# Skip, residual and rounding rest of a gated cross-attention block handed to TensorE and ScalarE, its statistics and low weight parts placed anew

## The chip, the cores and the metric

One core of a Trainium2 chip runs one launch of the kernel. The metric is the device time of that launch in microseconds, the median of several executions. Every engine (TensorE, VectorE, ScalarE, GpSimd, and SyncE, which only issues transfers) takes its own instructions in order and waits on semaphores for the others. In the rows PE is TensorE's matmul, PEld its weight load, DVE VectorE, ACT ScalarE, POOL GpSimd and SP SyncE.

## The reference, cut to what matters

```python
# x (4, 256, 256), ctx (4, 256, 128); NS = 16 states, DI = 256 channels, L = 256 steps
xb = einsum('ed,bld->bel', in_proj_w, ctx)             # then a causal conv of 4 taps
u = silu(conv(xb) + conv_b)
x_dbl = einsum('ke,bel->bkl', x_proj_w, u)             # dt_lo (8), Bm (16), Cm (16)
delta = softplus(einsum('er,brl->bel', dt_proj_w, dt_lo) + dt_proj_b)
state = state * exp(delta * A) + (delta * u) * Bm      # a scan over L for each (channel, state)
y = sum_n state * Cm + D * u
x = x + tanh(g_xattn) * y * silu(layernorm(x))
h = silu(ln(x) @ w_gate) * (ln(x) @ w_up)              # ln(x) = layernorm(x), width 1024
h = keep the two of each four neighbours that are largest in magnitude
x = x + tanh(g_ffn) * (h @ w_down)
```

## The kernel before, in words

Time runs along the free dimension of the scan. A batch has 16 units of two states by 256 channels (128 partitions hold 64 channels of two states, two halves of 256 steps make 512 columns), so 64 units in all. For a unit ScalarE writes `decay` = exp(delta * A) to PSUM (two activations, a ring of N_DECAY = 3), VectorE makes `drive` = du * B (ring of 4) and scans decay and drive into `state` (ring of 4), GpSimd makes `prod` = state * C (ring of 6), and TensorE sums `prod` over the states with a 0/1 matrix into `y_ps`, three units later (SUM_LAG). Around the units stand, once per batch, steps of these names: `conv` (in projection and taps), `gate_in` (silu of the conv into `u`; for batch 1 also `z_gate`, the silu of normed x, of batches 0 and 1, with a table load on either side), `x_dbl` (ScalarE copies B and C rows to `bc_rows`, from where they go through DRAM to `bc_all`; VectorE copies `low`), `step` and `softplus`, `delta`, `spread` (du to `du_ps`), `context` and `shift` (statistics of x), `finish` (skip term and gate product into `mixed`), `residual`, `norm`, `normed` (second layernorm, transposed and split into a rounded part `xnt_hi` and its rest `xnt_lo`), `gate` and `up` (12 matmuls each, four steps of each per batch, three products of hi and lo parts), `silu`, `compare`, `sign` and `wins` (which two of four stay), `down`, `result`. `split_up` cuts each quarter of the two weight matrices into `up_hi` (ScalarE) and `up_lo` (VectorE for quarters 1 and 3, GpSimd for 0 and 2).

The order on each engine is a table, PLACED: a step's entry for an engine is a slot in units (T=22.6 stands behind unit 22 on TensorE), and slots above 64 only order what follows the last scan. An engine does not pass a step whose semaphore is missing. Two rules of the code matter here: a PSUM bank may be overwritten only after its last reader, and the step list ahead of the units is written out by hand in `order()`.

```python
AHEAD = ((1,), (1,), (1,), (1,), (1, 2), (2,), (), (1,))   # which drives stand before scan n
if n >= N_STATE: dve.wait_ge(prod_ready, n - N_STATE + 1)
if n >= N_DECAY: act.wait_ge(scanned, n - N_DECAY + 1)
```

## Time and profile before

| what | value |
|---|---|
| median of 3 runs | 220.44 us (220.29 to 224.34) |
| profiled execution | 221.87 us, span from first to last instruction 220.1 us |
| busy: TensorE, VectorE, ScalarE, GpSimd | 179.1, 178.5, 131.3, 128.3 us |
| mean granted TensorE clock | 0.887 of full |
| moved by DMA | 16.80 MB |

The span is that of the profiled execution; its own time is 1.8 us above its span and 1.4 us above the median. Busy times count overlapping work of one engine once. An engine that waits is idle, and the row of the instruction behind the wait names what released it.

### The profile page before, as it was taken

Reading aid. Unit: us, or ns where it says so; the run is one execution under the profiler, and the core shown is the slowest. Engines: PE = TensorE matmul, PEld = TensorE weight load, DVE = VectorE, ACT = ScalarE, POOL = GpSimd, SP = SyncE. Lnnn points to the kernel's source line nnn. Section 1 sums busy time; section 2 is a strip of 40 time slices with the busy share of each in tenths; the row PEclk is TensorE's granted clock in tenths of the full one; section 3 lists DMA queues with packets and bytes.
Section 4 is the critical chain, followed back from the end, with each engine's and each line's share of the span. In section 5 each row is a group of like instructions: output and inputs, shape, how many; then the busy total and the mean of one; then the engine's idle time right before and its main releaser. Section 6 shows DMA issues by size and latency. Waiting matters only on the chain. (4 is left out here: it accounts for less than half of the span.)

```text
span 220.1 us, 3279 instructions
## 1 busy us (share of the span) xinstructions
PE 179.1 (81%) x1086; PEld 126.8 (58%) x1086; DVE 178.5 (81%) x295; ACT 131.3 (60%) x248; POOL 128.3 (58%) x120
## 2 busy tenths in 40 slices
PE   8369645796574499996899999579999998999891
PEld 7235332453231269673567885535769865899681
DVE  0578999999999999799998997997989979333921
ACT  3575299958536928989956589757446970113300
POOL 2503466599978949989885994999544631100000
PEclk9856978599766599999999999955999999999998
DMA  5219994984089000300069610000001000010001
GB/s 142 87 57 242 299 404 156 211 171 97 6 182 203 0 0 22 78 0 0 2 147 214 151 23 0 0 1 0 4 0 48 3 0 0 0 51 0 1 0 51
DMA packets 7969, 16.80 MB, mean 76 GB/s; under 512 B 1160, under 2 KB 5776, under 8 KB 7184
## 3 DMA queue, kind: packets, MB, share of 16 engines
q1 hardware_dynamic: 7808, 16.57, 29.5%
q8 instruction: 9, 0.15, 0.3%
q14 instruction: 8, 0.07, 0.1%
q10 hardware_dynamic: 144, 0.02, 0.1%
HBM read 13.84 MB, written 1.18 MB: 68 GB/s over the span
## 5 line engine op out<-in xcount | busy, mean ns | idle before, releaser
L426 POOL TENSOR_TENSOR prod<-state,bc_all 128x512 f32<-128x512 f32 x64 | 82.7, 1306 | 28.8 <-DVE state L706 27.3
L706 DVE TENSOR_TENSOR_SCAN state<-decay,drive 128x512 f32<-128x512 f32 x64 | 77.5, 1214 | 0.2
L475 ACT ACTIVATE decay<-delta_d,a_neg 128x255 f32<-128x255 f32 x96 | 40.8, 467 | 10.9 <-DVE state L706 9.9
L812 PE MATMUL y_ps<-prod,gather 128*64 128x256 f32 x256 | 41.3, 430 | 6.7 <-POOL prod L426 6.6
L630 DVE TENSOR_TENSOR drive<-du_ps,bc_all 128x512 f32<-128x512 f32 x64 | 42.6, 678 | 1.2 <-PE du_ps L878 0.9
L917 PE MATMUL work<-xnt_lo,up_hi 128*128 128x256 f32 x120 | 35.5, 296 | 0.0
L917 PE MATMUL work<-xnt_hi,up_lo 128*128 128x256 f32 x120 | 33.9, 283 | 0.0
L917 PE MATMUL work<-xnt_hi,up_hi 128*128 128x256 f32 x120 | 33.9, 282 | 0.0
L812 PEld LDWEIGHTS y_ps<-prod,gather 128*64 128x64 f32 x256 | 16.6, 148 | 22.1 <-POOL prod L426 11.0
L917 PEld LDWEIGHTS work<-xnt_lo,up_hi 128*128 128x128 f32 x120 | 22.9, 191 | 5.0 <-issue 4.6
L917 PEld LDWEIGHTS work<-xnt_hi,up_lo 128*128 128x128 f32 x120 | 22.9, 191 | 0.0
L917 PEld LDWEIGHTS work<-xnt_hi,up_hi 128*128 128x128 f32 x120 | 22.9, 191 | 0.0
L944 PE MATMUL work<-down_sb,h_kept 128*128 128x256 f32 x96 | 22.9, 387 | 0.0
L590 ACT ACTIVATE up_raw<-work 128x512 f32<-128x512 f32 x16 | 9.5, 596 | 18.1 <-PE work L917 17.9
L944 PEld LDWEIGHTS work<-down_sb,h_kept 128*128 128x128 f32 x96 | 17.5, 190 | 4.4 <-issue 1.9
L475 ACT ACTIVATE decay<-work,a_neg 128x255 f32<-128x255 f32 x32 | 12.5, 443 | 7.9 <-DVE state L706 6.6
L840 PE MATMUL work<-ctx_t,in_taps 128*128 128x256 f32 x48 | 14.4, 432 | 2.8 <-ACT sp_pos L543 2.8
L761 DVE TENSOR_TENSOR h<-up_raw,work 128x512 f32<-128x512 f32 x14 | 9.4, 678 | 8.6 <-PE work L917 3.9
L448 POOL TENSOR_TENSOR leads<-up_raw 128x768 f32<-128x768 f32 (+2 forms) x12 | 15.0, 1280 | 1.8 <-ACT up_raw L608 1.8
L878 PE MATMUL du_ps<-du,ident 128*64 128x256 f32 x64 | 12.4, 508 | 3.2 <-DVE drive L630 3.2
L931 PE MATMUL work<-beats,plus_b 128*128 128x256 bf16 x48 | 9.6, 294 | 5.9 <-ACT beats L616 2.7
L840 PEld LDWEIGHTS work<-ctx_t,in_taps 128*128 128x128 f32 x48 | 9.2, 210 | 8.4 <-issue 4.2
(111 smaller groups left out, 260.0 us busy)
## 6 DMA issues: line engine op xcount, KB each, us to landing
bc_all<-bc_rows_dram SPq DMA_DIRECT2D x6, 1024.0 KB, 9.6
delta_d<-sp_abs SPq DMA_DIRECT2D x12, 128.0 KB, 2.4
x_sb<-in_x_dram SPq DMA_DIRECT2D x4, 256.0 KB, 12.4
bc_all<-bc_rows_dram SPq DMA_DIRECT2D x2, 512.0 KB, 10.0
up_raw<-in_w_gate_dram SPq DMA_DIRECT2D x1, 1024.0 KB, 12.5
up_raw<-in_w_up_dram SPq DMA_DIRECT2D x1, 1024.0 KB, 14.5
down_sb<-in_w_down_dram SPq DMA_DIRECT2D x1, 1024.0 KB, 16.8
bc_all<-bc_rows_dram SPq DMA_DIRECT2D x2, 384.0 KB, 6.9
```

The lines of the kernel that those rows point to most:

```text
L426: pool.tensor_tensor(prod[:, n % N_PROD], state[:, n % N_STATE], bc_all[:, b % 2, 1, step[2] % NH][:, None].broadcast_to([P, 2, L]), ALU.m ...
L448: pool.tensor_tensor(leads[:, at:at + m], h_abs[:, step[2], 0:m], h_abs[:, step[2], d:d + m], ALU.subtract).then_inc(leads_ready, 1)
L475: last = act.activation(decay[n % N_DECAY][:, r, 1:L], steps[:, 1:L], ACT.Exp, scale=a_neg[:, 2 * c + r, np:np + 1])
L590: act.activation(gate_s[:, i // 2, 2 * (i % 2):2 * (i % 2) + 2], bank[:], ACT.Silu if last else ACT.Copy).then_inc(gate_ready if last else ...
L630: dve.tensor_tensor(drive[:, n % N_DRIVE], du_ps[:], bc_all[:, b % 2, 0, np][:, None].broadcast_to([P, 2, L]), ALU.mult).then_inc(drive_re ...
L706: dve.tensor_tensor_scan(state[:, n % N_STATE].rearrange("p a t -> p (a t)"), decay[n % N_DECAY][:].rearrange("p a t -> p (a t)"), drive[: ...
L812: last = pe.matmul(y_ps[HALF * r:HALF * r + HALF, c], gather[:], prod[:, n % N_PROD, r], start=(np == 0), stop=(np == NH - 1), tile_positi ...
L840: last = pe.matmul(bank[:, c], in_taps[:, k, c * P:(c + 1) * P], ctx_t[:, b, k:k + L], start=(k == 0), stop=(k == TAPS - 1))
L878: last = pe.matmul(bank[HALF * half:HALF * half + HALF, r], ident[:, HALF * r:HALF * r + HALF], src[:, c], start=True, stop=True, tile_pos ...
L917: last = pe.matmul(bank[:, m], a[:, k, w, j, cols], x_[:, k], start=(t == 0), stop=(t == len(terms) - 1))
L931: last = pe.matmul(bank[:, m], sign[:], beats[:, c, at], start=(t == 0), stop=(t == 2))
L944: last = pe.matmul(bank[:, tt if one else 0], h_kept[:, c, j, tt * P:(tt + 1) * P], down_sb[:, c, j], start=(c == 0 and j == 0), stop=(c = ...
```

## The change

It rewrites the table PLACED, the hand written list in `order()`, and moves work:

- All four batches of x are loaded at the start (two on ScalarE's queue, two on SyncE's), before, one was. Their statistics (`stats`) are taken by VectorE in the front, before and behind the first `low` copy, with one `moments` step and one `shift` for all four.
- The softplus of batch 0: its positive part goes to ScalarE, and the half of channels c = 1 to GpSimd, behind the first three units' decays.
- The skip term is a matmul with a diagonal matrix, `skip_diag`, that opens each sum in `y_ps`; tanh(g_xattn) is folded into it and into the C columns of `xproj_t`. `finish` is then one product on VectorE; GpSimd's is gone.
- For batches 0 to 2 `residual` adds x on TensorE (four plain fp32 matmuls with the identity beside four that transpose), and ScalarE copies the bank to `x2`. Batch 3 keeps the add on VectorE.
- For batches 0 to 2 the rest of the rounding is made by TensorE (`rest`: transpose again, less `xnt_hi`), and ScalarE copies it to `xnt_lo`. Batch 3 keeps VectorE's subtraction.
- `low` of batches 1 to 3 is copied by ScalarE, `up_lo` is made by GpSimd alone, and `wins` of batches 0 and 1 takes two masks at once.

```diff
 PLACED = {
...
-    ("step", 1): dict(T=5.25), ("gate_in", 1): dict(A=3.6), ("x_dbl", 1): dict(T=5.05, V=5.4, A=4.35), ("bc", 1): dict(S=10),
...
+    ("split_up", 1): dict(A=9.5, G=11.3), ("step", 1): dict(T=8.45), ("gate_in", 1): dict(A=1.3),
...
 def order():
-    steps = [((T, A), ("load",)), ((G, V), ("masks",)), ((T, A, V), ("conv", 0)), ((A,), ("gate_in", 0)), ((T, A, V), ("x_dbl", 0)),
-             ((S,), ("bc", 0)), ((T,), ("step", 0)), ((A, V), ("softplus", 0)), ((A,), ("tables",)), ((G,), ("taps",)),
-             *(((T,), (kind, 0, 0)) for kind in ("spread_delta", "spread")), ((T,), ("spread_delta", 0, 1)),
-             ((S,), ("weights",)), ((A,), ("masks",)), ((A, V), ("ahead",))]
+    steps = [((T, A), ("load",)), ((G, V), ("masks",)), ((T, A, V), ("conv", 0)), ((G,), ("taps",)),
+             ((A,), ("gate_in", 0)), ((V,), ("stats", 0)), ((V,), ("stats", 1)), ((T, A, V), ("x_dbl", 0)), ((S,), ("bc", 0)), ((T,), ("step", 0)),
+             ((V,), ("stats", 2)), ((V,), ("stats", 3)), ((A, V), ("softplus", 0, 0)), ((A,), ("tables",)),
+             ((T,), ("spread_delta", 0, 0)), ((T,), ("spread", 0, 0)), ((G, V), ("moments",)), ((S,), ("weights",)),
+             ((A, V), ("ahead",)), ((A, G), ("softplus", 0, 1)), ((A,), ("masks",))]
...
-                "step": lambda: (pos_ready, C * (b + 1) if b else key[2] + 1), "residual": lambda: (x2_ready, C * (b + 1)),
+                "step": lambda: (pos_ready, C * (b + 1)), "residual": lambda: (x2_ready, C * (b + 1)),
...
-            sp.dma_start(x_sb[:, 0], x[0].rearrange("(c p) d -> p c d", p=P)).then_inc(x_loaded[0], 16)
+            for later in range(2, B):
+                sp.dma_start(x_sb[:, later], x[later].rearrange("(c p) d -> p c d", p=P)).then_inc(x_loaded[later], 16)
...
+                elif kind == "softplus" and b == 0:
+                    pool.wait_ge(du_ready, 1)
+                    pool.wait_ge(exp_ready, C)
+                    pool.tensor_scalar(sp_back[:, 1], sp_exp[:, 1], 1.0, 1.0, ALU.add, ALU.subtract).then_inc(back_ready, 1)
...
+                    pool.tensor_tensor(du[:, 1], delta[:, 1], u[:, 0, 1], ALU.mult).then_inc(du_ready, 1)
...
-                elif kind == "finish":
-                    n = C * b + step[2]
-                    pool.wait_ge(skip_added, n + 1)
-                    pool.wait_ge(z_ready, b + 1)
-                    pool.tensor_tensor(mixed[:, step[2]], mixed[:, step[2]], z_gate[:, b % 2, step[2]],
-                                       ALU.mult).then_inc(mixed_ready, 1)
...
+                    for first in range(2):
+                        act.dma_start(x_sb[:, first], x[first].rearrange("(c p) d -> p c d", p=P)).then_inc(x_loaded[first], 16)
...
+                    for c in range(C):
+                        act.activation(skip_diag[:, c], ident[:], ACT.Identity, scale=skip_g[:, c:c + 1]).then_inc(masks_cast, 1)
...
+                        act.activation(low[:, b % 2], bank[2 * NS:2 * NS + DR, 0], ACT.Copy).then_inc(low_ready, 1)
...
+                elif kind == "residual":
+                    bank = has(act, step)
+                    act.wait_ge(z_ready, b + 1)
+                    act.activation(x2[:, b], bank[:], ACT.Copy).then_inc(x2_ready, C)
...
+                elif kind == "rest":
+                    act.wait_ge(rest_ready, b + 1)
+                    act.activation(xnt_lo[:], work[BANK["normed", b][0]][:], ACT.Copy).then_inc(xnt_lo_ready, 1)
...
-                    dve.scalar_tensor_tensor(mixed[:, c], u[:, b % 3, c], skip_sb[:, c:c + 1], y_ps[:, c], ALU.mult,
-                                             ALU.add).then_inc(skip_added, 1)
+                        dve.wait_ge(rest_ready, b)
+                    dve.tensor_tensor(mixed[:, c], y_ps[:, c], z_gate[:, b % 2, c], ALU.mult).then_inc(mixed_ready, 1)
...
+                if np == 0:
+                    pe.wait_ge(masks_cast, 5)
+                    pe.wait_ge(u_ready, b + 1)
+                    pe.wait_ge(*((mixed_ready, C * b + c) if n else (pos_ready, C)))
+                    for r in range(2):
+                        pe.matmul(y_ps[HALF * r:HALF * r + HALF, c], skip_diag[:, c, HALF * r:HALF * r + HALF], u[:, b % 3, c],
+                                  start=True, stop=False, tile_position=(0, HALF * r))
...
-                            last = pe.transpose(bank[:, lt, c * P:(c + 1) * P], mixed[:, c, lt * P:(lt + 1) * P], ident[:])
+                            cols = slice(c * P, (c + 1) * P)
+                            last = pe.matmul(bank[:, lt, cols], mixed[:, c, lt * P:(lt + 1) * P], ident[:], start=True,
+                                             stop=(b == B - 1))
+                            if b < B - 1:
+                                last = pe.matmul(bank[:, lt, cols], ident[:], x_sb[:, b, lt, cols], start=False, stop=True)
...
+                elif kind == "rest":
+                    bank = work[BANK["normed", b][0]]
+                    pe.wait_ge(masks_cast, 5)
+                    pe.wait_ge(xnt_hi_ready, b + 1)
+                    for k in range(KB):
+                        for lt in range(C):
+                            cols = slice(lt * P, (lt + 1) * P)
+                            pe.matmul(bank[:, k, cols], xn[:, lt, k * P:(k + 1) * P], ident[:], start=True, stop=False)
+                            last = pe.matmul(bank[:, k, cols], minus_r[:], xnt_hi[:, k, cols], start=False, stop=True)
+                    last.then_inc(rest_ready, 1)
```

Three places of the new order. First ScalarE around the first units; before:

```order
L487 ACTIVATE minus_b<-ident 128x128
L475 ACTIVATE decay<-work,a_neg 128x255 x14
L497 ACT_TABLE_LOAD
L508 ACTIVATE u<-work,small_sb 128x256 x2
L457 ACTIVATE z_gate<-x_sb,shift,rstd 128x256 x4
L516 ACT_TABLE_LOAD
L475 ACTIVATE decay<-work,a_neg 128x255 x2
```

And now:

```order
L482 ACTIVATE decay<-work,a_neg 128x255 x6
L547 ACTIVATE sp_abs<-y_ps,small_sb 128x256
L549 ACTIVATE sp_exp<-sp_abs 128x256
L550 ACTIVATE sp_pos<-y_ps,small_sb 128x256
L552 ACTIVATE sp_ln<-sp_exp 128x256
L495 ACTIVATE plus_b<-ident 128x128
L496 ACTIVATE minus_b<-ident 128x128
L497 ACTIVATE minus_r<-ident 128x128
L500 ACTIVATE skip_diag<-ident,skip_g 128x128 x2
L482 ACTIVATE decay<-work,a_neg 128x255 x4
L510 ACT_TABLE_LOAD
L526 ACTIVATE u<-work,small_sb 128x256 x2
```

The decays of seven units stood ahead of `gate_in` of batch 1, now those of five; the second half of the softplus and five small matrices stand among them.

Second VectorE ahead of the first scan; before:

```order
L644 SCALAR_TENSOR_TENSOR u<-work,small_sb,u 128x253 x2
L664 COPY low<-work 8x256
L675 TENSOR_SCALAR sp_pos<-work,small_sb 128x256
L677 TENSOR_SCALAR sp_back<-sp_exp 128x256
L679 TENSOR_TENSOR sp_back<-sp_exp,sp_back 128x256
```

And now:

```order
L671 SCALAR_TENSOR_TENSOR u<-work,small_sb,u 128x253 x2
L677 BN_STATS stats<-x_sb 128x6 x2
L680 BN_AGGR moments<-stats 128x2 x2
L677 BN_STATS stats<-x_sb 128x6 x2
L680 BN_AGGR moments<-stats 128x2 x2
L691 COPY low<-work 8x256
L677 BN_STATS stats<-x_sb 128x6 x2
L680 BN_AGGR moments<-stats 128x2 x2
L677 BN_STATS stats<-x_sb 128x6 x2
L680 BN_AGGR moments<-stats 128x2 x2
L695 TENSOR_SCALAR sp_back<-sp_exp 128x256
```

The statistics of two batches stand ahead of the `low` copy and of two behind it.

Third the end of TensorE's list, behind the last of batch 3's gate and up matmuls (with names as above, `decay` being the bank that batch 3's down product borrows); before:

```order
L944 MATMUL decay<-down_sb,h_kept 128x256 x4
L931 MATMUL work<-beats,plus_b 128x256 x3
L931 MATMUL work<-beats,minus_b 128x256
L931 MATMUL work<-beats,plus_b 128x256 x2
L931 MATMUL work<-beats,minus_b 128x256 x2
L931 MATMUL work<-beats,plus_b 128x256
L931 MATMUL work<-beats,minus_b 128x256 x3
L944 MATMUL decay<-down_sb,h_kept 128x256 x12
```

And now:

```order
L984 MATMUL decay<-down_sb,h_kept 128x256 x8
L971 MATMUL work<-beats,plus_b 128x256 x3
L971 MATMUL work<-beats,minus_b 128x256
L971 MATMUL work<-beats,plus_b 128x256 x2
L971 MATMUL work<-beats,minus_b 128x256 x2
L971 MATMUL work<-beats,plus_b 128x256
L971 MATMUL work<-beats,minus_b 128x256 x3
L984 MATMUL decay<-down_sb,h_kept 128x256 x8
```

Four of the twelve last down matmuls moved ahead of the last twelve `wins`.

## Rows read from the trace of the kernel before

**Rows 1.** The page: busy time by engine, then VectorE in 40 slices

```profile
PE 179.1 (81%) x1086; PEld 126.8 (58%) x1086; DVE 178.5 (81%) x295; ACT 131.3 (60%) x248; POOL 128.3 (58%) x120
...
DVE  0578999999999999799998997997989979333921
```

**Rows 2.** Busy time by stretch from the first gate matmul to the last down

```profile
79.30:99.90 20.60, 20.60 (x150) 15.70 (x148) 19.08 (x29) 17.13 (x32) 17.79 (x15) 1.00 0.12 27
...
140.80:152.80 12.00, 7.94 (x33) 3.62 (x32) 10.54 (x18) 8.03 (x13) 12.00 (x12) 0.59 0.00 1
...
165.10:193.40 28.30, 27.34 (x195) 22.64 (x194) 22.24 (x40) 13.54 (x20) 9.64 (x9) 1.00 0.03 10
193.40:215.70 22.30, 21.44 (x153) 19.49 (x152) 9.94 (x20) 4.41 (x6) 0.00 (x0) 1.00 0.04 13
sum 136.40, PE 127.11 PEld 97.72 DVE 110.40 ACT 80.34 POOL 78.44; mean PE 15.89 PEld 12.21 DVE 13.80 ACT 10.04 POOL 9.81
```

**Rows 3.** Groups by form: busy us, mean ns of one, idle before

```profile
L668 DVE TENSOR_TENSOR up_lo<-up_raw,up_hi 128x1024 fp32r<-128x1024 f32 x2 | 3.2, 1599 | 0.0
...
L406 POOL TENSOR_TENSOR up_lo<-up_raw,up_hi 128x1024 fp32r<-128x1024 f32 x2 | 4.7, 2362 | 0.0
...
L728 DVE SCALAR_TENSOR_TENSOR x_sb<-work,gains,x_sb 128x256 f32<-128x256 f32 x8 | 3.5, 474 | 2.0 <-PE work L893 2.0
...
L650 DVE BATCH_NORM_STATS2 stats<-x_sb 128x6 f32<-128x256 f32 x8 | 2.9, 406 | 0.0
...
L751 DVE TENSOR_TENSOR xnt_lo<-work,xnt_hi 128x512 fp32r<-128x512 f32 x4 | 2.8, 692 | 5.1 <-ACT xnt_hi L582 5.1
...
L664 DVE COPY low<-work 8x256 f32<-8x256 f32 x4 | 1.7, 416 | 1.4 <-PE work L852 1.3
```

**Rows 4.** VectorE in order of time: first statistics, first drive, scans

```profile
9.71 0.42 DVE L664 COPY low<-work 8x256 f32<-8x256 f32 x1 [1.27 <-PE work L852]
...
17.97 0.69 DVE L630 TENSOR_TENSOR drive<-du_ps,bc_all 128x512 f32<-128x512 f32 x1 [0.86 <-PE du_ps L878]
...
19.84 0.72 DVE L650 BATCH_NORM_STATS2 stats<-x_sb 128x6 f32<-128x256 f32 x2
...
31.46 1.22 DVE L706 TENSOR_TENSOR_SCAN state<-decay,drive 128x512 f32<-128x512 f32 x1
```

**Rows 5.** ScalarE in order of time, batch 1's gate_in

```profile
28.38 1.28 ACT L497 ACT_TABLE_LOAD   x1
...
30.40 2.08 ACT L457 ACTIVATE z_gate<-x_sb,shift,rstd 128x256 f32<-128x256 f32 x4
```

**Rows 6.** Transfers of the first 12 us: queue, packets, MB, share

```profile
q1 hardware_dynamic: 1184, 1.26, 38.4%
```

**Rows 7.** TensorE in order of time: costs of its kinds, and its longest gap

```profile
61.39 1.11 PE L893 MATMUL work<-ident,mixed 128*128 128x128 f32 x4 [0.40 <-POOL mixed L432]
...
101.66 0.49 PE L931 MATMUL work<-beats,plus_b 128*128 128x256 bf16 x3 [1.74 <-issue]
...
117.65 1.99 PE L944 MATMUL work<-down_sb,h_kept 128*128 128x256 f32 x8
119.48 0.60 PE L900 MATMUL work<-ident,mixed 128*128 128x128 f32 x4
...
128.95 1.52 PE L812 MATMUL y_ps<-prod,gather 128*64 128x256 f32 x12
...
143.47 0.82 PE L931 MATMUL work<-beats,plus_b 128*128 128x256 bf16 x3 [2.66 <-ACT beats L616]
...
148.78 1.97 PE L878 MATMUL du_ps<-du,ident 128*64 128x256 f32 x8 [1.40 <-DVE drive L630]
```

**Rows 8.** The chain that ended last, in order of time: its end

```profile
184.50 0.74 POOL mixed L432
...
210.47 5.20 PE decay L944 x24
...
215.69 0.48 DVE x_sb L789
```

More of the change, by code:

```diff
@@ new lines @@
+    ("conv", 3, 0): dict(T=33.05), ("conv", 3, 1): dict(T=33.25), ("conv", 3, 2): dict(T=34.7), ("conv", 3, 3): dict(T=35.8),
+    ("gate_in", 3): dict(A=35.6), ("x_dbl", 3): dict(T=36.8, A=35.7), ("bc", 3): dict(S=47.45), ("step", 3): dict(T=37.4),
+    ("softplus", 3): dict(A=38.45, V=41.9, G=40.45), ("delta", 3): dict(G=41.65), ("dup_delta", 3): dict(S=47.45),
+    ("finish", 0, 0): dict(V=10.7), ("finish", 0, 1): dict(V=19.15), ("residual", 0): dict(T=18.4, V=21.55, G=19.75, A=18.45),
+    ("norm", 0): dict(V=22.9, A=21.1), ("normed", 0): dict(T=22.75, A=22.9), ("gate", 0, 1): dict(T=25.75, A=25.5),
@@ new lines @@
+    ("up", 0, 0): dict(T=26.8, V=30.55), ("gate", 0, 2): dict(T=26, A=26.95), ("gate", 0, 0): dict(T=25, A=24.4),
+    ("gate", 0, 3): dict(T=26.15, A=27.6), ("silu", 0): dict(A=28.5), ("up", 0, 1): dict(T=27.25, V=30.85),
+    ("up", 0, 3): dict(T=30.9, V=32.95), ("wins", 0, 0, 0): dict(T=35.15, V=36.65), ("up", 0, 2): dict(T=28, V=31.4),
+    ("wins", 0, 1, 1): dict(T=36.6, V=37.25), ("compare", 0, 0): dict(A=28.7, G=31.05),
+    ("wins", 0, 0, 1): dict(T=35.85, V=36.7), ("compare", 0, 1): dict(A=32.05, G=32.95), ("down", 0, 0, 0): dict(T=36.85),
@@ new lines @@
+    ("down", 0, 0, 1): dict(T=38.52), ("result", 0, None): dict(V=43.25, S=57.55), ("down", 0, 1, 0): dict(T=40.05),
+    ("wins", 0, 1, 0): dict(T=36.2, V=37.15), ("down", 0, 1, 1): dict(T=40.1), ("finish", 1, 0): dict(V=27.75),
+    ("norm", 1): dict(V=38.95, A=37.07), ("residual", 1): dict(T=34.9, V=36.5, G=36.1, A=34.05), ("finish", 1, 1): dict(V=33),
+    ("normed", 1): dict(T=37.4, A=38.35), ("gate", 1, 0): dict(T=40.9, A=42.5), ("gate", 1, 1): dict(T=42.05, A=44.2),
+    ("gate", 1, 2): dict(T=42.4, A=44.55), ("gate", 1, 3): dict(T=42.7, A=46.1), ("silu", 1): dict(A=46.5),
@@ L645, in _ @@
                                                      u[:, 0, c, k:], ALU.mult, ALU.add).then_inc(tapped[c][k], 1)
-                elif kind == "context":
+                elif kind == "stats":
                     dve.wait_ge(x_loaded[b], 16)
```

227 lines of the change are left out of this document (109 added, 118 removed).

## The prediction

> **What bounds the kernel now.** I read the page first. TensorE and VectorE are both busy for 81% of the span, ScalarE and GpSimd for some 60%; VectorE's slices read 7 to 9 from the third to the thirty-fourth, and 3 after it [rows 1]. So there are three stages: a front of 18 us, a middle that VectorE's scans pace, and an end without scans. The busy times by stretch then show that the middle changes hands. From the first gate matmul at 79.3 us to the last down at 215.7, TensorE is busy for 127.1 of 136.4 us and VectorE for 110.4; from 79.3 to 99.9 TensorE has no gap at all, from 165.1 on it is the busiest by far, and only between 140.8 and 152.8 does it idle, for 4.1 us, at a granted clock of 0.59 [rows 2]. Before 79.3 VectorE leads; after it TensorE is nearly full. The chain of waits ends in TensorE's down product, one add on VectorE and the store [rows 8].
>
> **VectorE, up to the first gate matmul (unit 25).** The statistics of x cost two bn_stats in 0.72 us and some 0.8 us of small steps, 1.5 a batch [rows 3, 4]; three batches of them stand in this stretch: 4.5. `low` of two batches, 0.42 each: 0.8. Two `up_lo` quarters: 3.2. The residual add of batch 0, 2 x 0.46: 0.9. The subtraction for `xnt_lo`, 0.69, with the wait for ScalarE ahead of it, which over four batches is 5.1 us and here some 0.8: 1.5. Together 10.9 us leave VectorE. The skip term becomes a product of the same size on the same engine, and two masks of 256 columns at once cost what two apart do; both are taken at 0.
>
> **What is given back in the front.** (a) VectorE idles 1.27 us ahead of the first `low` [rows 4]; the statistics of two batches need about 2.05 there, so `low`, and with it the step product, softplus and the first drive at 17.97, come 0.8 later. The other two batches fit into the wait for the softplus's exp. All x at the start adds 0.77 MB to 1.26 MB [rows 6]; at the quarter MB per us that this gives over the five busy us or so the last lands near 10.3 us, before the third statistics begin. I take 0.3 for what it takes from the first context load, bounds 0 and 2. (b) The half softplus that leaves VectorE stood in a wait for TensorE's spread, so it gives 0; on GpSimd it is five steps of some 0.75, and the first `prod` begins at about 24.5 instead of 20.0, which four state buffers just cover. (c) The costly one: `conv` of batch 1 now waits for the second half of the softplus, and its last two matmuls for the first sum. ScalarE's `gate_in` block of 1.28 + 0.84 + 2.08 + 1.28 = 5.5 us [rows 5] then runs from about 26 to 32 us with only five decays ahead of it instead of seven. Scan 5 waits for it: I get 33.7 us for its end, where it now ends at 32.7 (it starts at 31.46 and lasts 1.22 [rows 4]), though VectorE has shed 2.5 us of statistics by then. That takes 3.2. (d) From unit 7 to 25 I find two waits for ScalarE of 0.8 and some 1.0, since exp of the next softplus now stands behind copies of the bank (0.6 each). Sum: 0.8 + 0.3 + 3.2 + 1.8 = 6.1. **The first gate matmul is then 10.9 - 6.1, about 5 us earlier**, near 74.3; bounds 1.5 and 9.
>
> **TensorE, from there on.** What it gets, at the upper clock: a sum is 0.5 us for four records (1.52 for twelve), and a skip product has its form; five of the eight come after the first gate: 2.5. An fp32 matmul of 256 columns takes 1.92 / 4 = 0.48, so 0.24 for 128 columns; a transpose 0.11 (four in 0.44 of the 0.60) [rows 7]. The residual of batches 1 and 2 is 8 x 0.23 - 0.44 = 1.35 each, of batch 3 0.5: 3.2. `rest` is four such and four of the cheaper kind (0.06 to 0.12), 1.25 each, two of them: 2.5. One pair of conv matmuls that stood ahead of the first gate now stands behind: 1.0. **Sum 9.2 us more**, bounds 7 and 12.
>
> **What TensorE can win back.** Of the 136.4 us, 9.2 are gaps in my list of them (1.7 and 1.0 between 99.9 and 105, 0.5 at 137, 2.65 ahead of the first `wins` of batch 1, 1.4 ahead of the spread at 148.8 [rows 7], and 0.7, 0.3 and 0.8 late), and about 3.9 are the price of the lower clock from 143.5 to 152.8: four transposes take 1.05 there and at 61.4 us, against 0.44 [rows 2, 7]. So 13.1 us are no work. VectorE sheds another 5 in this stretch (one batch of statistics 1.7, `low` 0.4, two residual adds 1.8, two subtractions 1.2 and their waits), GpSimd four products of 0.73, so gaps that end on them can close; a residual and a skip product now stand right in the 2.65 gap and fill 1.8 of it; and if it is filled the clock may stay. In the end part, GpSimd's 0.74 between the last sum and the residual goes [rows 8], and with four of the last twelve down matmuls ahead of the last `wins` the gap of 0.8 there closes. All of it would be 11.5; I take 8.9. Bounds 0 and 12.
>
> **The store.** The first half of the last output no longer waits for the whole tail: 0.4 off.
>
> **The sum.** 220.1 - 5.0 + 9.2 - 8.9 - 0.4 = 215.0 us of span. The profiled execution took 221.87, 1.8 above its span, but the median is 220.44, which is 0.3 above the span; I add 0.3: **215.3 us**, 2.3% less.
>
> A rule against one part: the two `up_lo` quarters take GpSimd 2.36 us each where VectorE's take 1.20 and 2.00 (mean 1.60), the longer one beside a product of GpSimd [rows 3]. The Trainium skill, "GPSIMD Engine Reference", section 4.1 "Engine selection", would leave two-input elementwise work on VectorE, GpSimd being about twice as slow. By it these 3.2 us would be kept on VectorE and the first gate would come at 77.5, and the time would be 218.5. The trace agrees on the ratio (2.36 to 1.20), but GpSimd is busy for 58% and VectorE for 81%.
>
> **Rivals.** First, **TensorE pays for everything** (slower side). The new matmuls come where it has no gap (79.3 to 99.9, 165.1 to 193.4), and the gaps stay, because they end on chains of latency (silu with two table loads, compare, sign) that the change leaves. Then 220.1 - 5.0 + 9.2 - 0.4 + 0.3 = 224.2, and 226 if the first gate is only 3 us earlier. It decides as soon as less than 4 of the 13.1 come back. For it speaks that no gap in that list is filled by VectorE's statistics; against it that VectorE is at 10.5 of 12 us in the worst stretch. Second, **VectorE was the pace throughout** and TensorE's gaps were all its fault: 12 come back and the front loses half as much: 220.4 - 8 + 9.2 - 12 - 0.4 = 209.2, about 210. Third, **half way**: the front's waits are as I say and 5 us come back: 219. Fourth, **the front stalls on x**: the statistics stand at the head of VectorE's queue, and if batch 3's x lands at 14 us instead of 10.3, `softplus` of batch 0 and all behind it slide by about 2 to 3 us: 217.5 to 218.
>
> **How the numbers follow.** Forecast 0.40 (213 to 217.5), VectorE the pace 0.20 (208 to 212), half way with the stalled front 0.25 (217 to 220), TensorE pays 0.15 (221 to 226). The range reaches from 209.5 to 222.5, which leaves out the far ends of the second and first rivals. About 2% is what a measurement of this kernel can tell from no change; 2% less is 216.0. Faster by over 2%: the second rival and three quarters of the forecast's band, 0.50. Slower by over 2% (224.8): 0.07. Within: 0.43.
>
> **What the profile after would show.** Right: first drive near 19 us, first `prod` near 24.5, scan 5 behind a wait for a decay near 32, first gate matmul at 73 to 76; TensorE over 95% busy from there to the end, with no stretch near half clock. Each residual bank before batch 3 should take 1.8 us at full clock, and `rest` 1.25. VectorE's busy time should be 17 us less, some 161; TensorE's about the same, as shorter gaps and more work in a shorter span. Wrong: if the first gate comes before 71 the front's waits were overrated; if the gaps ahead of batch 1's `wins` are still over 2 us and the clock falls there, the first rival holds. Fp32 matmuls of 128 columns at over 0.3 us each would push all of it to the slow side.

## The result: 1.6% slower, and the profile after

| what | before | after |
|---|---|---|
| median | 220.64 us (220.29 to 224.34, 4 runs) | 224.32 us (222.63 to 225.07, 4 runs) |
| ratio after to before | | 1.0161, 95% interval 1.0082 to 1.0241 |
| profiled execution, its span | 221.87, 220.1 us | 225.07, 223.3 us |
| first gate matmul to the end of the last down | 79.31 to 215.65 us: 136.3 | 78.25 to 220.54 us: 142.3 |

The time predicted was 215.3 us. What came is the number of the first rival, TensorE pays for everything (224.2), though, as the runs below show, not its parts. Ratios leave disturbed runs out, so they can differ a little from the quotient of two medians.

The page of the changed kernel, busy time and two of the lines of slices (40 slices of 5.6 us), answers to [rows 1]:

```profile
PE 187.5 (84%) x1194; PEld 138.2 (62%) x1194; DVE 169.1 (76%) x260; ACT 137.0 (61%) x264; POOL 128.3 (57%) x116
...
DVE  0864879899989777879998778898994669622671
...
PEclk9655799555999599999999999998899999999999
```

VectorE is 9.4 us less busy and TensorE 8.4 more. The busy time by stretch, against [rows 2] (length, then busy time of TensorE, its weight loads, VectorE, ScalarE, GpSimd, the granted clock, the DMA share and GB/s):

```profile
78.20:99.90 21.70, 21.70 (x158) 17.24 (x157) 16.80 (x23) 19.83 (x36) 18.87 (x16) 0.98 0.15 31
...
143.10:158.00 14.90, 10.11 (x68) 6.15 (x68) 13.53 (x20) 10.44 (x18) 11.64 (x11) 0.89 0.00 1
...
169.90:198.90 29.00, 27.73 (x203) 23.49 (x202) 20.01 (x38) 11.62 (x16) 5.90 (x5) 1.00 0.03 10
198.90:220.50 21.60, 21.42 (x153) 19.57 (x152) 10.60 (x20) 4.62 (x7) 0.00 (x0) 1.00 0.05 18
sum 142.30, PE 133.87 PEld 105.71 DVE 108.02 ACT 84.62 POOL 75.01; mean PE 16.73 PEld 13.21 DVE 13.50 ACT 10.58 POOL 9.38
```

From the first gate matmul on TensorE works 6.8 us more (133.9 against 127.1) and idles 8.4 us where it idled 9.3. The gaps of 1.74 us ahead of the first sums at 101.66 and of 1.02 ahead of 105.15 of the kernel before closed, and others opened behind them. Its time line, with the idle time ahead of a row in brackets, answers to [rows 7]:

```profile
100.09 0.38 PE L920 MATMUL work<-ident,mixed 128*128 128x128 f32 x2
100.31 0.39 PE L923 MATMUL work<-x_sb,ident 128*128 128x128 f32 x2
...
101.97 0.65 PE L829 MATMUL y_ps<-u,skip_diag 128*64 128x256 f32 x4
...
108.03 0.49 PE L971 MATMUL work<-beats,plus_b 128*128 128x256 bf16 x3 [2.11 <-DVE h_kept L793]
...
118.68 0.49 PE L939 MATMUL work<-ident,mixed 128*128 128x128 f32 x2
118.93 0.30 PE L940 MATMUL work<-xnt_hi,minus_r 128*128 128x128 f32 x1
...
148.80 0.49 PE L971 MATMUL work<-beats,plus_b 128*128 128x256 bf16 x3 [2.02 <-ACT x_sb L593]
...
153.98 0.50 PE L971 MATMUL work<-beats,plus_b 128*128 128x256 bf16 x3 [2.16 <-DVE h_kept L793]
```

A residual bank runs from 100.09 to the skip product at 101.97, 1.9 us, a rest from 118.68 to 120.17, 1.5 us. Ahead of the sums of the comparisons (`beats`, the step `wins`) stand three gaps of 2.0 to 2.2 us. The one at 148.8 ends on ScalarE's copy of the residual bank, which the change brought. The two at 108 and 154 end on VectorE's `h_kept`. Ahead of it on VectorE stand the statistics of x2 and the add of epsilon to its variance (`veps`). At 154 that add is most of the wait, here with its neighbours in order of time:

```profile
149.23 0.72 DVE L748 BATCH_NORM_STATS2 stats<-x_sb 128x6 f32<-128x256 f32 x2
149.87 0.29 DVE L751 BATCH_NORM_AGGREGATE moments<-stats 128x2 f32<-128x6 f32 x2
150.20 3.04 DVE L753 TENSOR_SCALAR veps<-moments 128x2 f32<-128x2 f32 x1
153.15 1.28 DVE L793 SCALAR_TENSOR_TENSOR h_kept<-work,h 128x512 f32<-128x512 f32 x2
```

GpSimd in the same time:

```profile
147.00 3.76 POOL L455 TENSOR_TENSOR leads<-up_raw 128x768 f32<-128x768 f32 x3
150.69 2.53 POOL L439 TENSOR_TENSOR prod<-state,bc_all 128x512 f32<-128x512 f32 x2
153.32 0.71 POOL L448 TENSOR_TENSOR rstd<-veps,power 128x2 f32<-128x2 f32 x1
```

An add of two values in each partition takes 3.04 us; at 67.40 and 193.47, where GpSimd is idle, it takes 0.17. It ends at 153.24, with GpSimd's second product (150.69 + 2.53 = 153.22). At 106.31 the same add takes 0.99 us, behind 1.0 us of statistics, ahead of the `h_kept` that the gap at 108 waits for.

Ahead of the first gate matmul, TensorE of the kernel before:

```profile
74.44 1.11 PE L900 MATMUL work<-ident,mixed 128*128 128x128 f32 x4 [4.25 <-ACT mixed L576]
...
79.31 0.39 PE L917 MATMUL work<-xnt_lo,up_hi 128*128 128x256 f32 x1
```

and of the changed kernel:

```profile
70.81 0.66 PE L930 MATMUL work<-ident,mixed 128*128 128x128 f32 x4 [3.19 <-ACT mixed L600]
...
73.59 0.80 PE L939 MATMUL work<-ident,mixed 128*128 128x128 f32 x2
74.04 0.45 PE L940 MATMUL work<-xnt_hi,minus_r 128*128 128x128 f32 x1
...
76.34 1.98 PE L835 MATMUL y_ps<-prod,gather 128*64 128x256 f32 x8
78.25 0.58 PE L957 MATMUL work<-xnt_lo,up_hi 128*128 128x256 f32 x1
```

The transposes (L900, L930) come 3.6 us earlier than before, but from them to the gate matmul it is 7.4 us and no longer 4.9. TensorE works all that time. Soon behind the gap of 3.19 us the granted clock falls, and the first rest runs at the lower of the two levels (0.50 from 73.59 to 76.34), 2.8 us where the same work takes 1.5 at 118.68. The sums stand behind it, then the gate matmul. ScalarE's copy, which gives `xnt_lo`, waits for it too:

```profile
76.45 0.60 ACT L609 ACTIVATE xnt_lo<-work 128x512 fp32r<-128x512 f32 x1 [2.48 <-PE work L940]
```

It ends at 77.05, while TensorE is still at the sums (to 78.25), so it holds up nothing: the rest costs by its own place in TensorE's list.

The end of the chain, against [rows 8]: GpSimd's product is gone, and so are the waits near the end.

```profile
212.19 3.46 PE decay L984 x16
215.65 1.31 PE work L971 x12
216.96 3.60 PE decay L984 x16
220.56 0.02 issue
220.58 0.48 DVE x_sb L808
```

### The profile page after: what moved, and what is told of

It reads as the page before. It is cut to its first block and busy times, and to the rows that moved or that the text cites. A ratio compares the mean times of both kernels' runs of the same rounds, so it can differ in the third digit from the quotient of the medians.

```text
span 223.3 us, 3462 instructions
## 1 busy us (share of the span) xinstructions
PE 187.5 (84%) x1194; PEld 138.2 (62%) x1194; DVE 169.1 (76%) x260; ACT 137.0 (61%) x264; POOL 128.3 (57%) x116
## 5 line engine op out<-in xcount | busy, mean ns | idle before, releaser
L439 POOL TENSOR_TENSOR prod<-state,bc_all 128x512 f32<-128x512 f32 x64 | 80.9, 1284 | 29.6 <-DVE state L724 20.5
L835 PEld LDWEIGHTS y_ps<-prod,gather 128*64 128x64 f32 x256 | 17.7, 146 | 14.9 <-issue 5.4
L863 PE MATMUL work<-ctx_t,in_taps 128*128 128x256 f32 x48 | 15.2, 463 | 1.9 <-ACT sp_pos L550 1.9
L863 PEld LDWEIGHTS work<-ctx_t,in_taps 128*128 128x128 f32 x48 | 10.3, 230 | 6.9 <-ACT sp_pos L550 2.7
L635 ACT ACTIVATE up_raw<-h 128x1024 f32<-128x1024 f32 x8 | 8.5, 1056 | 9.0 <-DVE h L776 8.9
```

The source lines that it names most:

```text
L439: pool.tensor_tensor(prod[:, n % N_PROD], state[:, n % N_STATE], bc_all[:, b % 2, 1, step[2] % NH][:, None].broadcast_to([P, 2, L]), ALU.m ...
L835: last = pe.matmul(y_ps[HALF * r:HALF * r + HALF, c], gather[:], prod[:, n % N_PROD, r], start=False, stop=(np == NH - 1), tile_position=( ...
L863: last = pe.matmul(bank[:, c], in_taps[:, k, c * P:(c + 1) * P], ctx_t[:, b, k:k + L], start=(k == 0), stop=(k == TAPS - 1))
```

## The experiments

"Changed" is the changed kernel. Each run was compared with the kernel before on the same chip; the ratios are to that. The changed kernel itself gives 1.0161 and, in its second run, 1.0144.

**The changed kernel again.** No edit.

> The changed kernel itself once more, as the mark for the other runs beside it. Its own runs span 222.6 to 225.1 us. If the trace's 3.04 us statistics step of batch 2 (a 128x2 add that takes 0.17 elsewhere) is chance of one execution, it should be short here. 222.5 to 225.

Measured: 225.03 us, ratio 1.0144 (1.0047 to 1.0241). The add lasts 3.01 us again, and the three gaps are 2.08, 2.03 and 2.13 us. So the wait is no accident of one execution.

**The two epsilon adds in the two-input form**, in the changed kernel and in the kernel before (shown is the add for x2; that for x is changed alike):

```diff
-dve.tensor_scalar(veps2[:, b], moments2[:, b, :, 1], EPS, None, ALU.add)
+dve.scalar_tensor_tensor(veps2[:, b], moments2[:, b, :, 1], EPS, moments2[:, b, :, 1], ALU.add, ALU.max)
```

> The changed kernel with its small add of the variance's epsilon written as a scalar_tensor_tensor (two tensor inputs) in place of a tensor_scalar (one). Theory L (VectorE's tensor_scalar waits while GpSimd runs; in the trace of after the 128x2 add took 0.99 and 3.04 us, both ending with a GpSimd instruction): each takes 0.2 us, the gaps of TensorE ahead of batch 1's and batch 0's wins shrink by 2 to 3 us together, time 220.5 to 222. Theory T (TensorE's added work alone is the loss): within 0.5 us of the changed kernel.

> The kernel before with only the epsilon add written as a scalar_tensor_tensor. Its trace has that add at 0.17 us at best but 0.47, 0.56 and 0.86 us beside GpSimd's products. Theory L: 0.2 us each, up to 1.2 us less in all, of which perhaps half shows: 219.8 to 220.4. Rival: nothing measurable.

Measured: changed 223.84 us, ratio 1.0142 (1.0067 to 1.0217), the add still 3.02 us; before 220.75 us, ratio 0.9992 (0.9956 to 1.0028), its adds still 0.46, 0.55, 0.87 and 1.22 us where GpSimd works. Both forms wait.

**The rest of batches 0 to 2 back on VectorE.** Run twice.

```diff
-    ("rest", 0): dict(T=23.9, A=24.01), ("rest", 1): dict(T=39.5, A=42.06), ("rest", 2): dict(T=55.95, A=58.76)
+    ("rest", 0): dict(V=23.9), ("rest", 1): dict(V=39.5), ("rest", 2): dict(V=55.95)
...
-                elif kind == "normed":
+                elif kind in ("normed", "rest"):   # VectorE: xnt_lo = bank - xnt_hi
```

> The changed kernel with one part undone: the rest of the rounding is VectorE's subtraction again for all batches; TensorE's eight matmuls and ScalarE's copy of batches 0 to 2 are gone. Theory T (each microsecond of TensorE work behind the first gate matmul counts): 2 x 1.5 us of matmuls leave, and the first gate comes 2 us earlier since the half clock stretch of 2.8 us goes: 3 to 5 us less, 219 to 221. Rival V (VectorE is the pace, so 3 x 0.69 us more on it costs): 1 us more or equal.

> The kernel with the rounding rest of batches 0 to 2 back on VectorE, a second time, with more rounds. The first comparison gave 0.993 of the kernel before; the same with the rest of batch 0 alone gave 1.000 and 1.007. If 0.993 holds, the rest of batches 1 and 2 is worth another 1.5 us and this version beats both kernels; if it comes out at 0.998 to 1.005, the two versions are equal and neither beats the kernel before.

Measured: 219.67 us, ratio 0.9928 (0.9889 to 0.9967), and 220.1 us, ratio 0.9919 (0.9887 to 0.9951). This one step cost the changed kernel 2.3% by these ratios, more than it lost. Against the kernel before the gain is smaller than they say: the mean of all twelve executions of the second run, 219.84 us, is 0.997 of the kernel before's, and that of all ten of the first 0.995. So the version without the step beats the changed kernel clearly and the kernel before by 0.3 to 0.8%. In the first run's profile the first gate matmul stands at 76.23 although its first drive comes 0.7 us later (19.65), the add takes 0.37 us, and TensorE's time line has

```profile
106.49 0.49 PE L971 MATMUL work<-beats,plus_b 128*128 128x256 bf16 x3 [1.29 <-DVE h_kept L793]
...
147.43 0.49 PE L971 MATMUL work<-beats,plus_b 128*128 128x256 bf16 x3 [2.02 <-ACT x_sb L593]
```

and no third gap. In the second run's profile, an execution of 221.44 us, the add takes 3.05 us again and the third gap is 2.17: that wait comes and goes with where the add falls among GpSimd's instructions.

**The rest of batch 0 alone back on VectorE** (its slots become V=23.9, and ScalarE and `finish` count one rest less). Run twice.

> The changed kernel with the rounding rest of batch 0 alone taken back to VectorE's subtraction; batches 1 and 2 keep the products and ScalarE's copy. With all three taken back the time fell by 4.7 us. Theory F (the front: at half clock the products take 2.8 us ahead of the first gate matmul, and the chain is longer by the two passes from TensorE to ScalarE): the first gate matmul comes 2 us or more earlier, near 76.2, and the time falls by about 2: 222.3. Theory T (TensorE's own work in its full stretch): each of batches 1 and 2 costs its 1.3 to 1.5 us, so they hold the other 2.7. Rival (phase): the gain of taking all back came from VectorE's wait of 3.04 us ahead of the second batch's comparison sums, which a shift of a few tenths removes; then this kernel gives either all 4.7 or none.

> The kernel with the rounding rest of batch 0 alone back on VectorE, a second time and on the same chip as its neighbours. Expected as before: 219 to 221.5, ratio to the kernel before 0.995 to 1.003.

Measured: 221.29 us, ratio 1.0002 (0.9974 to 1.003), and 221.77 us, ratio 1.0072 (1.0032 to 1.0112). TensorE of the first run:

```profile
69.71 0.89 PE L932 MATMUL work<-ident,mixed 128*128 128x128 f32 x4 [2.40 <-ACT mixed L600]
...
73.58 1.98 PE L837 MATMUL y_ps<-prod,gather 128*64 128x256 f32 x8
75.49 0.58 PE L959 MATMUL work<-xnt_lo,up_hi 128*128 128x256 f32 x1
```

The first gate comes at 75.49 against 78.25. Not all of these 2.8 us are the rest's: 1.1 stand ahead of the transposes (69.71 against 70.81), and the clock falls earlier here. Like is compared with like in the run with the statistics later (below), whose transposes wait 2.40 us and run at the same clock:

```profile
69.70 0.90 PE L930 MATMUL work<-ident,mixed 128*128 128x128 f32 x4 [2.40 <-ACT mixed L600]
...
78.24 0.58 PE L957 MATMUL work<-xnt_lo,up_hi 128*128 128x256 f32 x1
```

There it is 8.54 us from the transposes to the gate, here 5.78, so 2.8 us are the rest's after all. The first drives say the same: the gate comes 59.3 us behind them in the changed kernel (59.2 and 59.3 in the runs with the two-input add and with the statistics later) and 56.5, 56.6 and 56.6 in the two runs here and with all rests back. In both profiles the long wait is gone as well (add 0.50 and 0.56 us in the first, 0.29 and 0.55 in the second). Theory F holds: batch 0's rest is 0.9 to 1.6% of the time, and those of batches 1 and 2 are the other 0.7 to 1.5%.

**The residual add of batches 0 to 2 back on VectorE**, first where its statistics stand, then (resadd) up to two units earlier, at once behind the scan beside which TensorE transposes:

```diff
-    ("residual", 1): dict(T=34.9, V=36.5, G=36.1, A=34.05)
+    ("residual", 1): dict(T=34.9, V=36.5, G=36.1), ("resadd", 1): dict(V=34.95)   # the second kernel alone has resadd
...
-                            last = pe.matmul(bank[:, lt, cols], mixed[...], ident[:], start=True, stop=(b == B - 1))
-                            if b < B - 1:
-                                last = pe.matmul(bank[:, lt, cols], ident[:], x_sb[:, b, lt, cols], start=False, stop=True)
+                            last = pe.transpose(bank[:, lt, cols], mixed[...], ident[:])
```

> The changed kernel with the residual add of batches 0 to 2 back on VectorE (2 adds of 0.46 us each batch) and TensorE back to plain transposes; ScalarE's copy of the residual bank goes too. Theory T (the new products of TensorE stand in its full stretch and cost their own time): TensorE sheds 1.35 us for each of batches 1 and 2 and up to that for batch 0, where 8 products took 1.94 us against 0.44 for transposes; the gap of 2.02 us ahead of the spread at 148.8, which ended on ScalarE's copy of that bank, changes its releaser to VectorE. Time 1.5 to 4 us below the changed kernel, 221 to 223. Theory V (VectorE's relief is needed there, since TensorE's gaps end on VectorE's compare): the six adds put 2.8 us back on VectorE, the compares come later by 0.9 a batch and the time is equal to the changed kernel's or up to 2 us more.

> The residual add of batches 0 to 2 back on VectorE as before, but its two adds placed at once behind the scan during which TensorE transposes, not two units later beside the statistics; TensorE has plain transposes. With the adds beside the statistics TensorE waited 4.50 and 4.73 us for them, since its next sums need the same bank, and the time rose by 4 us over the changed kernel. Theory T (the residual's products cost TensorE their 1.35 us a batch): with that wait gone the time is 2 to 3 us below the changed kernel, 222. Theory V (VectorE's six adds of 0.46 and ScalarE's fast release of the bank are worth what the products cost): equal to the changed kernel or above, 224.5 to 227.

Measured: 229.12 us, ratio 1.0377 (1.0312 to 1.0443), and 226.91 us, ratio 1.0283 (1.0237 to 1.033). Both are slower than the changed kernel. In the first, the bank in which TensorE has its next sums is freed too late:

```profile
107.65 0.80 PE L966 MATMUL work<-beats,plus_b 128*128 128x256 bf16 x3 [4.50 <-DVE x_sb L745]
...
153.74 0.80 PE L966 MATMUL work<-beats,plus_b 128*128 128x256 bf16 x3 [4.73 <-DVE x_sb L745]
```

In the second that gap is 0.48 us, but the first gate comes at 80.12 instead of 78.25 (0.7 of it is a later first drive, 0.7 the two adds), and from there to batch 3's it takes 120.2 us as in the changed kernel (120.5), with TensorE 1.8 us less busy. That 1.35 us a batch come back was wrong at both places tried for the adds. Theory V holds there: the residual's products, though batch 1's stand where TensorE has no gap, are worth their place. A better place for the adds is not excluded.

**Rest and residual both back**, the residual beside its statistics:

> The changed kernel with both back on VectorE: the subtraction for the rounding rest and the residual add. By theory T the two gains add: the rest alone gave 5 us, so with the residual 7 to 8 us below the changed kernel, 216 to 218, clearly below the kernel before. By theory V the residual gives nothing more than the rest alone gave: 219.5 to 221.

Measured: 227.07 us, ratio 1.0275 (1.0226 to 1.0324). The waits are 4.51 and 4.73 us again. Against the rest alone (0.9928) the residual's return costs 3.5%, at the place that has these waits.

**No skip term at all, and the skip term truly undone** (VectorE adds `skip_g` times u while it reads y_ps, GpSimd multiplies by the gate):

```diff
-                    for r in range(2):
-                        pe.matmul(y_ps[...], skip_diag[...], u[:, b % 3, c], start=True, stop=False, ...)
...
-  dve.tensor_tensor(mixed[:, c], y_ps[:, c], z_gate[:, b % 2, c], ALU.mult)
+  dve.scalar_tensor_tensor(mixed[:, c], u[:, b % 3, c], skip_g[:, c:c + 1], y_ps[:, c], ALU.mult, ALU.add)
+  pool.tensor_tensor(mixed[...], mixed[...], z_gate[...], ALU.mult)
```

> The changed kernel without the skip products (the term D times u is left out of the output, on any engine). TensorE sheds 8 times 0.5 us, of them 5 after the first gate; the ahead-standing skip product no longer waits for the reading of the accumulator of the first batch (5.63 us in the front). Theory T: 2.5 us less behind the first gate, and nothing to 1 us less ahead of it: 220.5 to 222.5. Theory F (the front's gate matmuls are late because the skip product waits for the accumulator and with it the spreads): the first gate comes 2 us or more earlier and the time is below 220.

> The changed kernel with the skip term back where it was: VectorE adds D u while it reads the accumulator, GpSimd multiplies by the gate, TensorE has no skip product. Left out altogether the skip products gave 3 us (221.55). Theory T (TensorE is the pace): 221.5 to 223, as far as GpSimd's eight steps of 0.73 us do not delay the residual. Theory V: 224.5 to 227, since each finish is now two steps in a row, and the residual's transposes wait for GpSimd, which is behind on its products.

Measured: without the term 221.55 us, ratio 1.0037 (1.0009 to 1.0065), first gate at 78.44; with it undone 227.45 us, ratio 1.0319 (1.027 to 1.0368). The first leaves the term out and bounds from above what the products cost, 1.2% of the changed kernel; the long wait in the add has gone in it too (0.56 us). It lies in what theory T expected; theory F, a first gate 2 us earlier, is refuted. The second shows what they replaced, in my slots for it: GpSimd waits 4.06 us for VectorE at 142.5 and is behind from there, and TensorE's time line has

```profile
152.03 0.80 PE L977 MATMUL work<-beats,plus_b 128*128 128x256 bf16 x3 [6.68 <-ACT x_sb L599]
```

GpSimd's slots were not tuned, so the 1.6% by which this is slower than the changed kernel is an upper bound of what the move gains. Whether it gains at all stays open.

**ScalarE's gate_in of batch 1 four decays later** (`("gate_in", 1)` from A=1.3 to 3.6, `("x_dbl", 1)` from A=3.7 to 4.35):

> The changed kernel with one thing moved in ScalarE's order: its block of four gate_in steps for batch 1 (5.5 us) stands behind four more decays. Theory of the prediction (the block delays the scans from unit 5 on by 3.2 us in the front): the idle 1.58 us of VectorE at 32.9 goes, scans of units 6 to 25 end 1.5 us earlier, but the time falls by at most 1 us, since the first gate waits for TensorE's chain of the rounding rest. Rival: all of it comes through, 1.5 us less and more. Second rival: conv of batch 1 comes so late that softplus 1 and drives from unit 8 on wait, the time is equal or 1 us more.

Measured: 225.97 us, ratio 1.0223 (1.0166 to 1.028). Scan 5 no longer waits, and VectorE then idles on:

```profile
36.15 0.69 DVE L657 TENSOR_TENSOR drive<-du_ps,bc_all 128x512 f32<-128x512 f32 x1 [2.43 <-PE du_ps L902]
```

The second rival holds: `gate_in` of batch 1 comes later, and the drives wait for what follows from it.

**The statistics behind the first h_kept**, in the changed kernel and with the rest on VectorE (`("residual", 1)` from V=36.5 to 36.72, `("residual", 2)` from 53.15 to 53.4):

> The changed kernel with one order swapped on VectorE at two places: the statistics of x2 of batches 1 and 2 stand behind the first h_kept steps and not ahead of them. Theory H (the small epsilon add waits 0.99 and 3.04 us, together with the statistics' 1.0 ahead of h_kept, and TensorE's sums of the comparisons wait for it): the gaps of TensorE of 2.11 at 108.0 and 2.16 at 154.0 fall to under 1 each, the time falls by 2 to 3 us: 222 to 223. Rival: the next link is the normalised copy of the same batch, which then comes later by as much, so that gate matmuls of the batch start no earlier and the time is the same as the changed kernel's.

> The rounding rest back on VectorE for batches 0 to 2, and the statistics behind the first h_kept steps. By theory H what this order gives comes on top of the 4.7 us of the rest: 217 to 218.5, below the kernel before by over 1%. If the rest's gain was in part the vanished wait of 3.04 us, the two overlap and it stays at 219 to 220.

Measured: 223.1 us, ratio 1.0114 (1.0082 to 1.0146); with the rest back 221.18 us, ratio 1.0007 (0.9969 to 1.0046). The gap of 2.11 us ahead of the sums at 108 falls to 0.23, and one of 1.64 ahead of a spread comes; that at 154 falls to 0.65. So theory H holds for the two gaps, but the time falls by 1.2 us, half of what it expected. Where the add does not wait, the order costs more than it gives.

**The epsilon add on GpSimd**, in the changed kernel and with batch 0's rest back:

```diff
-dve.tensor_scalar(veps2[:, b], moments2[:, b, :, 1], EPS, None, ALU.add).then_inc(s_veps, 1)
+pool.tensor_scalar(veps2[:, b], moments2[:, b, :, 1], EPS, None, ALU.add).then_inc(s_veps, 1)
```

> The changed kernel with the epsilon add of x2's variance (128 x 2 values, SBUF to SBUF) on GpSimd, ahead of its power, and no longer on VectorE. In every run so far VectorE's add lasted 0.17 us when GpSimd stood still and otherwise until one of GpSimd's instructions ended (0.99 and 3.04 us in the changed kernel), in the one-input form and in the two-input form alike. Theory P (VectorE and GpSimd share a way into SBUF that this add needs and the scans, which read one operand from PSUM, do not): with no such step there, h_kept starts 0.9 and 2.9 us earlier, TensorE's gap of 2.16 at 154 falls to 0.6 and that of 2.11 at 108 to about 1.2, and the time falls by 1.5 to 3 us, to 222 to 223. Rival (the wait belongs to the place, as a wait of VectorE for something else that only this instruction's record carries): h_kept or bn_aggr shows the same 1 and 3 us and the time stays at 224 to 225.

> The rounding rest of batch 0 on VectorE together with the epsilon add on GpSimd, as a candidate that beats both kernels. The rest of batch 0 alone gave 219.15 us in its profiled run and had waits of only 0.50 and 0.56 us in the add. Theory P: little is left to win there, 0 to 1 us more, 219 to 221. If it is above 222, GpSimd's extra step of some 0.7 us ahead of the power delays the normalised copy, and that is what e14 would show too.

Measured: 222.68 us, ratio 1.0113 (1.0033 to 1.0193); with the rest of batch 0 221.05 us, ratio 1.0028 (0.9998 to 1.0059). VectorE of the first:

```profile
148.79 0.72 DVE L750 BATCH_NORM_STATS2 stats<-x_sb 128x6 f32<-128x256 f32 x2
149.43 0.30 DVE L753 BATCH_NORM_AGGREGATE moments<-stats 128x2 f32<-128x6 f32 x2
149.89 0.69 DVE L793 SCALAR_TENSOR_TENSOR h_kept<-work,h 128x512 f32<-128x512 f32 x1 [0.16 <-PE work L971]
```

and GpSimd beside it:

```profile
150.26 2.50 POOL L439 TENSOR_TENSOR prod<-state,bc_all 128x512 f32<-128x512 f32 x2
152.73 0.21 POOL L448 TENSOR_SCALAR veps<-moments 128x2 f32<-128x2 f32 x1
```

h_kept starts in 0.16 us, beside a GpSimd that is as busy as before, and neither it nor the statistics waits; the gap at 154 is gone and the one at 108 is 1.12 us. From the first gate matmul to the last down it takes 139.5 us, where the four profiles with the add on VectorE and the rests on TensorE (the changed kernel twice, the two-input form, gate_in later) take 142.0 to 142.8. Theory P holds in the rows. In the whole time the gain, 1.0161 to 1.0113, lies within the intervals, and where the rest of batch 0 was back and the add short (1.0002 and 1.0072) it gives nothing.

**The best version tried**: the rest on VectorE, the add on GpSimd, and ScalarE's copy of batch 2's residual a pair of decays earlier (A=51.2 to 50.1).

> The rest of batches 0 to 2 on VectorE, the epsilon add on GpSimd, and ScalarE's copy of batch 2's residual bank one pair of decays earlier. Each is drawn from a measured wait: 2.8 us ahead of the first gate matmul, the add's 1.0 and 3.0 us, and TensorE's gap of 2.02 us ahead of batch 1's sums, which ends on that copy and of which 0.8 go. Theory: 217.5 to 219.5, 0.5 to 1.5% below the kernel before. Rival (what goes in one place comes back as a wait at the next): equal to the version with the rest alone, within 0.5 us.

Measured: 219.13 us, ratio 0.9946 (0.9916 to 0.9976). The gap ahead of batch 1's sums falls from 2.02 to 1.23 us, and 1.43 us come back ahead of the next ones, which end on ScalarE's `beats`. It beats the kernel before by 0.5%. The version with the rest alone has a ratio of 0.9919 beside it, but a higher median, 220.1 us: the two can't be told apart, as the rival said.

## Why the prediction was wrong

The span was forecast at 215.0 us and is 223.3, 8.3 more. 3.95 of it lie ahead of the first gate matmul (74.3 forecast, 78.25), 5.65 between it and the last down (136.3 + 9.2 - 8.9 = 136.6 forecast, 142.3), and 1.3 came back in the store.

- **The front up to the first drive: the time right, the reason not; that is luck.** First drive at 18.91 us (19 forecast), GpSimd's first `prod` at 24.86 (24.5). But the statistics cost `low` nothing: behind them VectorE still waits 0.41 us for TensorE. The loads of x cost nothing to speak of either: the first conv matmul waits 0.70 us for the context, and yet the four end at 5.73, where they ended at 5.75. What is later is the end of batch 0's `x_dbl` product, in the kernel before at a granted clock of 1.00 and now at 0.50. What lowered the clock there stays open.

```profile
8.64 1.03 PE L852 MATMUL work<-u,xproj_t 128*40 128x256 f32 x4 [2.89 <-ACT u L506]
...
8.74 1.90 PE L876 MATMUL work<-u,xproj_t 128*40 128x256 f32 x4 [3.01 <-ACT u L524]
```

- **gate_in ahead of scan 5: the mechanism right, the size near.** The scan waits 1.58 us ahead of 32.94 and scan 5 ends near 34.1 (33.7 forecast). By these figures 3.5 us are given back up to scan 5 (2.5 shed, 1.0 later); the sum takes 0.8 + 0.3 + 3.2 = 4.3 and so counts most of the later first drive twice.
- **The scans from there to scan 25: short.** Scan 25 ends at 74.77 us against 76.61 before, 1.8 earlier, where the sum, without the 1.5 of the subtraction that stands behind it, said 3.3. From the first drive to that end VectorE, before and after (columns as above):

```profile
17.97:76.61 58.64, 37.68 (x174) 20.15 (x172) 57.57 (x87) 40.28 (x84) 44.37 (x36) 0.76 0.69 178
...
18.91:74.77 55.86, 38.42 (x202) 23.26 (x202) 50.42 (x65) 41.77 (x91) 46.51 (x37) 0.77 0.62 157
```

7.2 us of work left and 4.4 us of idle time came. The waits behind scan 5 were sized well (1.6 us more than before, 1.8 forecast under (d)). What the sum had no term for are small steps from SBUF to SBUF beside a GpSimd instruction: `shift` of x2 takes 0.98 us at 68.64 (0.14 before) and `sp_back` 1.04 at 41.11 (0.40 before).
- **"The first gate matmul is then about 5 us earlier": failed.** It is 1.06 earlier. I counted what `rest` takes off VectorE (0.69 and a wait) as gained, and charged TensorE only for batches 1 and 2. Batch 0's stands in TensorE's own list ahead of the gate, 2.8 us at the lower clock (1.5 at the upper). The sum followed VectorE, but the gate matmul follows the end of TensorE's list, which is what leaves 1.06 of the 3.6 us by which the transposes come earlier. Batch 0's rest alone back on VectorE gives the 2.8 back.
- **TensorE's added work: right in kind.** Residual 1.9 us a bank where 1.8 was forecast, rest 1.5 instead of 1.25, skip 0.5 (101.97 to 102.45). Its busy time rose by 6.8 and not 9.2, as some of the time at the lower clock came back (0.89 from 143.1 to 158.0, against 0.59 [rows 2]).
- **"Of the 13.1 us I take 8.9": failed, and it is the larger miss.** Net of the sizes above 3.3 came back: 0.9 of idle time and some 2.4 of clock. The gap ahead of batch 1's first sums was 2.66 us and is 0.62 + 2.02, split by the skip product as forecast. But two of 2.1 us came in anew, both behind VectorE's h_kept, behind the statistics (1.0 us) and the add (0.99 and 3.04); with the add on GpSimd this stretch is 2.8 us shorter. I had taken all of a lighter VectorE for a faster answer; what counted was a step of two columns that waited for GpSimd, which at [rows 3]'s durations I had put among "0.8 us of small steps".
- **VectorE's busy time: wrong.** It fell by 9.4, not 17. Its 10.9 and 5 us hold the statistics of all four batches, which do not leave VectorE but only stand elsewhere. Some 13 us of work left it, and the small steps between SBUF and SBUF grew by 3.0: x2's add and that of x from 2.8 to 4.6 us together, `shift` from 1.0 to 1.5, `sp_back` from 1.2 to 1.9.
- **The store: better than forecast.** 1.7 us less from the last down to the end (2.8 against 4.5), not 0.4; against the profile of the kernel before with the two-input adds (3.3) it is 0.5. The two halves of 128 KB are now ready 1.7 us apart (adds at 218.85 and 220.58), where both adds ran at 215.69; from issue to landing they take 1.7 us instead of 2.9.
- **The rule against GpSimd's up_lo** was not tried by itself; nothing in the trace after ends on it.
- **The first rival gave the number by its sum, 224.2.** Its reason, that each product in the full stretch costs its own time, holds for `rest` and not for the residual, nor, as far as the run can say, for the skip term: undone, in the slots tried, both made the kernel slower. That its sum fits is luck: it takes 5 us off in the front where 1.1 came, and gives nothing back behind it, where 3.3 came back in spite of the new waits, and 1.3 more in the store. The step `rest` cost some 2%, the whole change 1.6%; what is left of the change gains 0.3 to 0.8%.

What stays open: why the add passes over one end of a GpSimd instruction and takes another (it waits through two products in the changed kernel, and only to the end of `leads` in others); what a well placed residual add or skip term on VectorE would give; and what lowers the clock under the first `x_dbl` product.

## What to carry to other kernels

Moving a step off the busy engine is judged by the path it stands on, not by its length: 0.69 us on VectorE became 2.8 us in TensorE's list ahead of the first gate, while the residual's eight products a batch were worth their time, against the two places tried for the add on VectorE. To forecast when a matmul starts, add up TensorE's own list ahead of it, at the clock that it will have there, and not only the engine that seems to set the pace. Before counting on a full engine to close its gaps, list for each gap the row that ends it and everything queued ahead of that row on its engine, the smallest steps too. A tiny step from SBUF to SBUF on VectorE beside a busy GpSimd had no fixed price here (0.27 to 3.05 us instead of 0.17), so it belongs behind what others wait for, or on GpSimd itself.

## What the runs showed of the hardware

The epsilon add of 128 x 2 values on VectorE lasted 0.17 us when GpSimd stood idle (at 67.40 and 193.47 in the changed kernel, at 153.96 with the statistics later), and otherwise until a GpSimd instruction ended, to 0.02 or 0.03 us in each case read: 153.24 and 153.22 in the changed kernel, 149.21 and 149.19 with the rest back, 150.23 and 150.20 without the skip products, 156.41 and 156.39 with the early residual. It did so with one SBUF input and with two. Scans, drives and h_kept, which read one operand from PSUM, never lengthened in the changed kernel beside the same GpSimd instructions (at most 1.22, 0.69, 0.69 us), nor did bn_stats (at most 0.43). The Trainium skill, "SBUF — State Buffer", section "SBUF: two separate sides", states that VectorE and GpSimd share one pair of ports by an exclusive lock, taken by VectorE's two-port modes and, against a GpSimd instruction that reads SBUF, by steps with two SBUF inputs, and held for a whole instruction. The trace agrees in that the two-input add waits, that steps with one operand in PSUM do not, and that each wait ends with an instruction of GpSimd; that the one-input add runs in a two-port mode no run here shows. With the add on GpSimd the stretch behind the first gate matmul is 2.8 us shorter. That the add may wait through two products, 2.5 us, and not through the first alone is in the trace and not explained by any run here.
